# Attention stage: a wait before the low queries, copies of the heads' outputs on two engines, 14 of 16 units scored from parts

### What does this kernel compute?

```python
scores = jnp.einsum('bqhd,bkhd->bhqk', q, k_all) * SCALE
scores = jnp.where(valid[:, None, None, :], scores, -1e+30)
probs = jax.nn.softmax(scores, axis=-1)
o = jnp.einsum('bhqk,bkhd->bqhd', probs, v_all)
return jnp.einsum('bse,de->bsd', o.reshape(bsz, seqlen, HQ * D), Wo)
```

### Which lines change?

`WHOLE` falls from five units of a pair to two. GpSimd issues the gathers of values ahead of the low queries of the same step, and the low queries wait also for a count of `scores_done`. The odd banks of the outputs are always copied by VectorE, with a semaphore of their own; ScalarE keeps the even ones. Before, VectorE copied only banks 2 and 3 of the very last pair.

```diff
-        WHOLE = (0, 6, 7, 8, 9)
+        WHOLE = (6, 8)
...
+        odd_outs_kept = sem("a_odd_outs_kept")
...
                 pool.wait_ge(q_hi_made, group_count(tile, unit) + 1)
+
+                wait(pool, scores_done, unit_count(tile, unit) - 1)
                 nc.gpsimd.tensor_tensor(q_lo[:, slot, first:last, :], q_seq[par][:, h + first:h + last, :],
...
-            pipeline(pool, TILES, UNITS, [(low_queries, HK - QUERIES_AHEAD), (load_values, HK // 2)])
+            pipeline(pool, TILES, UNITS, [(load_values, HK // 2), (low_queries, HK - QUERIES_AHEAD)])
...
-            def keep_last_outs(tile, unit):
...
+            def keep_odd_outs(bank):
+
+                def keep(tile, unit):
+                    if unit % PAIR != PAIR - 1:
+                        return
+                    dve.wait_ge(pv_done, unit_count(tile, unit) + 1)
+                    if unit % UNITS == PAIR - 1:
+
+                        wait(dve, folded_done, tile + unit // UNITS)
+                    if isinstance(tile, int) and (tile, unit, bank) == (0, PAIR - 1, 1):
+
+                        dve.wait_ge(w_hi_made, IN_HEADS)
                     for half in range(2):
-                        dst, src = heads_of(bank, BPT - 2 + half, half)
+                        dst, src = heads_of(bank, unit // HK % BPT - 1 + half, half)
                         ins = nc.vector.tensor_copy(dst, src)
-                    ins.then_inc(outs_kept, 1)
...
+                    ins.then_inc(odd_outs_kept, 1)
+                return keep
...
+            pipeline(dve, TILES, UNITS, [(await_scores, HK), (mask_and_max, HK), (invert, HK + 1), (low_keys, HK - 2), (normalise, HK + 1), (scale_weights, 0), (low_weights, 0), (make_constants, 0)] + [(keep_odd_outs(bank), HK + 4 + bank) for bank in range(1, OG, 2)])
...
-                    if last_visit(tile, unit) and bank >= OG // 2:
-                        return
...
-            pipeline(act, TILES, UNITS, [(keep_folded, HK + 8), (first_folded, HK), (keep_turned, HK + 3)] + [(keep_outs(bank), HK + 4 + bank) for bank in range(OG)]
+            pipeline(act, TILES, UNITS, [(keep_folded, HK + 8), (first_folded, HK), (keep_turned, HK + 3)] + [(keep_outs(bank), HK + 4 + bank) for bank in range(0, OG, 2)]
...
-                    wait(pe, outs_kept, (pair_count(tile, unit) - 1) * OG + i + 1)
+                    wait(pe, odd_outs_kept if i % 2 else outs_kept, (pair_count(tile, unit) - 1) * (OG // 2) + i // 2 + 1)
...
-                pe.wait_ge(outs_kept, (t + 1) * (UNITS // PAIR) * OG)
+                pe.wait_ge(outs_kept, (t + 1) * (UNITS // PAIR) * (OG // 2))
+                pe.wait_ge(odd_outs_kept, (t + 1) * (UNITS // PAIR) * (OG // 2))
```

More of the change, by code:

```diff
@@ L1035, in low_weights @@
                                         part_of(w[f"{name}_hi"], name, at).bitcast(F32), ALU.subtract).then_inc(w_lo_made, 1)
-            def keep_last_outs(tile, unit):
-                if not last_visit(tile, unit):
-                    return
-                dve.wait_ge(pv_done, unit_count(tile, unit) + 1)
-                for bank in range(OG // 2, OG):
+            def keep_odd_outs(bank):
[7 more added lines that the diff above has]
+                        dve.wait_ge(w_hi_made, IN_HEADS)
                     for half in range(2):
-                        dst, src = heads_of(bank, BPT - 2 + half, half)
+                        dst, src = heads_of(bank, unit // HK % BPT - 1 + half, half)
                         ins = nc.vector.tensor_copy(dst, src)
-                    ins.then_inc(outs_kept, 1)
-            pipeline(dve, TILES, UNITS, [(await_scores, HK), (mask_and_max, HK), (invert, HK + 1), (low_keys, HK - 2), (normalise, HK + 1), (scale_weights, 0), (low_weights, 0), (make_constants, 0), (keep_last_outs, HK + 4)])
+                    ins.then_inc(odd_outs_kept, 1)
+                return keep
+            pipeline(dve, TILES, UNITS, [(await_scores, HK), (mask_and_max, HK), (invert, HK + 1), (low_keys, HK - 2), (normalise, HK + 1), (scale_weights, 0), (low_weights, 0), (make_constants, 0)] + [(keep_odd_outs(bank), HK + 4 + bank) for bank in range(1, OG, 2)])
         @block.scalar
```

### What does the profiler show before the change?

One profiled execution on the slowest core, in us unless ns is written; L12 is line 12 of the kernel. 1 busy time (PEld: TensorE's weight loads), 2 busy tenths in 40 slices (PEclk: granted clock), 3 DMA queues, 4 the chain that ended last, 5 costly groups with the idle time before them and its releaser, 6 DMA issues. The chain is left out here.

```text
span 2058.7 us, 51070 instructions
## 1 busy us (share of the span) xinstructions
PE 2004.1 (97%) x15056; PEld 1816.5 (88%) x15056; DVE 1593.6 (77%) x4871; ACT 1580.7 (77%) x3838; POOL 769.9 (37%) x955
## 2 busy tenths in 40 slices
PE   7999999999998999999999999999999999998998
PEld 6888888888887999999999999999999999998997
DVE  2678787777767877878878878878878878875997
ACT  4378888888877887888887887888888878875564
POOL 0067666666663333333332333332332332330000
PEclk9999999999998999999999999999999999999999
DMA  6644434433367877877977878888878888781111
GB/s 188 186 137 127 121 113 127 124 113 103 103 184 236 279 266 251 296 267 250 296 264 257 290 260 268 279 263 276 271 264 283 265 261 292 255 284 50 42 52 47
DMA packets 344560, 426.60 MB, mean 207 GB/s; under 512 B 31953, under 2 KB 279633, under 8 KB 344466
## 3 DMA queue, kind: packets, MB, share of 16 engines
q1 hardware_dynamic: 307072, 292.95, 45.6%
q0 software_dynamic: 36288, 132.14, 19.0%
q10 hardware_dynamic: 1106, 0.38, 0.1%
HBM read 370.68 MB, written 54.67 MB: 207 GB/s over the span
## 5 line engine op out<-in xcount | busy, mean ns | idle before, releaser
L992 DVE CUSTOM_DVE_ANT_0 scored<-scores,mask_rows 128x544 f32<-128x544 f32 x512 | 368.0, 719 | 228.7 <-issue 215.9
L1191 PE MATMUL outs<-probs_t,v_seq 128*128 128x128 f32 x4096 | 541.2, 275 | 1.0 <-DMA v_seq<-in_v_cache,rows_now 1.0
L1191 PEld LDWEIGHTS outs<-probs_t,v_seq 128*128 128x128 f32 x4096 | 497.9, 192 | 1.3 <-issue 1.2
L954 POOL TENSOR_TENSOR q_lo<-q_seq,q_hi 128x256 fp32r<-128x256 f32 (+2 forms) x128 | 142.4, 1113 | 763.5 <-ACT q_hi L1079 763.5
L1057 ACT ACTIVATE probs<-scored,top 128x544 f32<-128x544 f32 x512 | 383.3, 749 | 15.0 <-DVE top L992 12.3
L1086 ACT ACTIVATE probs_t<-cached_t 128x512 f32<-128x512 f32 x512 | 301.5, 589 | 67.2 <-PE cached_t L1172 65.9
L1172 PE MATMUL cached_t<-ident,probs 128*128 128x128 f32 x2048 | 308.6, 273 | 0.1
L945 POOL DMA_INDIRECT v_seq<-in_v_cache,rows_now x252 | 251.6, 998 | 69.2 <-issue 69.2
L1011 DVE TENSOR_TENSOR k_lo<-k_seq,k_hi 128x544 fp32r<-128x544 f32 x352 | 265.6, 755 | 5.8 <-ACT k_hi L1068 5.8
L1068 ACT ACTIVATE k_hi<-k_seq 128x544 fp32r<-128x544 f32 x352 | 229.5, 652 | 51.2 <-PE scores L1158 51.2
L665 POOL TENSOR_TENSOR roped<-straight,crossed 128x512 f32<-128x512 f32 x160 | 206.3, 1289 | 161.6 <-DVE straight L601 121.4
(11 more groups left out here) (181 smaller groups left out, 3521.9 us busy)
## 6 DMA issues: line engine op xcount, KB each, us to landing
k_seq<-in_k_turned SPq DMA_DIRECT2D x1024, 128.0 KB, 4.2
q_kept<-x_in SPq DMA_DIRECT2D x128, 256.0 KB, 2.3
q_seq<-q_kept SPq DMA_DIRECT2D x64, 512.0 KB, 6.2
mask_rows<-mask_rows_kept SPq DMA_DIRECT2D x64, 272.0 KB, 7.0
v_seq<-in_w_turned SPq DMA_DIRECT2D x48, 256.0 KB, 3.7
v_kept<-x_in SPq DMA_DIRECT2D x128, 64.0 KB, 2.4
v_seq<-in_wo_turned SPq DMA_DIRECT2D x16, 512.0 KB, 4.1
k_kept<-x_in SPq DMA_DIRECT2D x32, 256.0 KB, 2.3
```

The costliest lines, as they stand in the source:

```text
L992: nc.vector.tensor_tensor_reduce(scored[:, unit % 2, :], scores[:, FIRST:LAST], mask[par][:, :], -SCALE, 3.0e38, ALU.add, ALU.min, top[:, ...
L1191: ins = nc.tensor.matmul(outs[:, i, quad * P:(quad + 1) * P], v_seq[par][:, c, h * D:(h + 1) * D], probs_t[:, unit % 2, c, :], start=(c == ...
```

### How fast was the old version?

| | |
|---|---|
| median of 3 runs | 2057.89 us (2055.65 to 2059.12) |
| the profiled execution | 2060.57 us, span 2058.7 us, granted TensorE clock 0.992 |
| busy over the span | PE 97%, PEld 88%, DVE 77%, ACT 77%, POOL 37% |
| 380 to 1744 us (most of the attention stage), of 1364.0 us | PE 1338.0, DVE 1078.0, ACT 1115.1, POOL 529.4 us busy |
| ScalarE's copies of one bank (two, timeline near 1222 us) | 0.66 us |
| low keys on VectorE, L1011 | x352, mean 755 ns |
| high keys on ScalarE, L1068 | x352, mean 652 ns |

### What was predicted before the run?

The prediction took TensorE to bound the attention stage: 2057.9 - 17.3 (TensorE's own work) - 8 (fewer stalls) = about 2032.5 us. It predicted 2032 us, between 2014 and 2052 us.

### Did it help?

New time over old: 1.0099, so slower.

The changed kernel takes 2078.20 us (median of 4 runs, 2074.05 to 2082.26) against 2057.68 us for the kernel before: a ratio of 1.0099 with a 95% interval of 1.0086 to 1.0112. It is 20.5 us slower; 2032 us were forecast. The profiled execution took 2074.05 us.

The account below looks back on a forecast made before the run.

Parts of the forecast that it names:

- TensorE's own saving: Attention stage, scores on TensorE: 96 of 512 units turn from whole to split, 0.18 us each, 17.3 us off.
- Less disturbance of VectorE by GpSimd's low queries: VectorE's steps beside low queries: part of the 0.37 us per group goes, taking 8 us off TensorE's stalls.
- 26 us of idle TensorE: Attention stage: TensorE is busy for 1338.0 of 1364.0 us, so only about 26 us are idle.
- The added wait starts the low queries only when the scores of the unit two before the group are done: Low queries on GpSimd: start some 0.8 us later, beside the masking and low keys, not beside the normalising.
- The copies of two banks of outputs by VectorE: Steps where units 6 and 8 need no low keys: two copies a pair, about 0.66 us each, steps still about 2.0 us.
- a VectorE without light steps: VectorE sets the pace: 47 + 42 us more on it, net +30 - 17 us, about 2071 us; chance of slower 0.08.

### Why was the prediction wrong?

It forecast 2032 us, 26 us faster; the change measured 20.5 us slower. **The main cause is that unit 0 of each pair of sequences is now scored from parts: with that unit alone put back to whole, the kernel took 2037.74 us, 0.9905 of the kernel before, instead of 2078.20 us, 1.0099 of it.** A unit scored from parts needs low keys from VectorE and high keys from ScalarE some steps ahead. Unit 0's low keys now meet GpSimd's low queries, once a pair of 16 units, and its high keys are wanted before they are loaded, once a tile of 32; both stop TensorE. (An interval, below, is the mean time from VectorE's masking of one unit to that of the next. Units are numbered in the tile, and units 0 and 16 are both "unit 0" of a pair. A group is four units whose low queries are made at once.)

- **TensorE's own saving (a whole unit 2.25 us, a split one 2.07, 96 of them: 17.3 us): right in size.** The interval of unit 9, newly split, fell from 2.25 to 2.09 us. TensorE's busy time fell by 15.7 us.
- **Less disturbance of VectorE by GpSimd's low queries (8 us, a guess out of 26 us of idle TensorE): there, but not where the prediction read it.** The step it read was the one ahead of unit 2 of a pair. There nothing was gained: the intervals of units 2 and 3 were 2.39 + 2.00 us and are 2.09 + 2.37. The gain came from groups that it did not show: units 10 and 11 fell from 2.93 + 2.00 to 2.09 + 2.37 us, unit 14 from 2.67 to 2.09. With unit 0 whole the kernel is 21 us under the kernel before, of which 64 x 0.18 = 11.5 us are TensorE's saving; about 10 us are left, from which the cost of the copies (below) is already taken. So 8 us was near the net amount by luck. The 26 us themselves are of 380 to 1744 us, but the first masking is at 625.84 us and the last at 1869.84: between these TensorE was idle for 22.5 us.
- **The step that failed: "The added wait starts the low queries only when the scores of the unit two before the group are done", and then beside masking and low keys, for which no price was set.** The prediction read this off one group and took it for all 128. GpSimd waited for these scores ahead of 66 groups only. For the others, once a sequence of eight units, it issues the four gathers of values first; they cannot begin until TensorE has weighed the old values, and they end after the wait would have let the low queries go. Where the wait decides, the low queries begin 0.04 us after the masking does, and low keys beside them take 1.02 instead of 0.70 us. Ahead of unit 15 they begin 0.71 us after it in 10 of 14 tiles and 1.4 us in 4, and unit 0's low keys take 1.73 and 2.42 us. The interval of unit 15 goes from 2.00 to 3.27 us. With the low queries moved between the third and the fourth gather, all else as in the change, the kernel took 2045.84 us, 0.9936 of the kernel before. With them ahead of all gathers it took 2089.37 us (1.0144): the collision went, but the values came late and TensorE waited for them 21 times in 800 us, up to 2.0 us.
- **What the prediction left out: with unit 0 split, the next sequence's keys are wanted earlier.** ScalarE makes the high keys three units ahead; while unit 0 was whole the first were those of unit 1. SyncE issues 16 page loads one after another, a little over 0.5 us each; the last has gone out about 11.9 us after the masking that frees the buffer starts, ScalarE wants the keys 15.2 us after it, and in the tiles with a wait it gets them after 15.6 to 17.9 us. It waited 20.3 us in the profiled execution, up to 2.8 us at a time. How much of the lateness is issuing and how much landing was not separated. The turned probabilities, which ScalarE copies behind the keys, came late with them and held TensorE. The interval of unit 31 went from 1.84 to 3.82 us. With half the page loads of a sequence made one load of as many bytes, these waits fell to 2.7 us and the kernel took 2067.43 us, 1.0037 instead of 1.0099: 13 us.
- **The copies of two banks of outputs by VectorE "fall into the two steps in which units 6 and 8 need no low keys, so each step still costs it about 2.0 us": half right.** In one of the two steps they fall together with a normalising held by the low queries, and the interval of units 7 and 23 is 2.60 instead of 2.19 us. With the copies on ScalarE again the kernel took 2068.35 us, 1.0036: they cost 13 us, not nothing. The prediction's own rival, a VectorE without light steps, named this part; but VectorE is 81% busy and does not set the pace on average. It fails in single steps.

The costs do not add up to the loss, and need not: the kernel with fewer key loads and the one without VectorE's copies each gained 13 us, the one with the low queries a gather earlier 34 us, of a loss that is 20.5 us net of the savings. The last two share the steps ahead of units 7 and 23, which go to 2.19 us in either. In a shorter pair the keys come later in it (with the copies gone, the interval at unit 31 rose from 3.82 to 4.31 us), so one remedy feeds another's wait. What a kernel with all three remedies would take was not tried, nor was one without the added wait.

### What carries over to other kernels?

Where engines walk the same units in a fixed order, cost a change step by step over a whole period, not from an average step: one step that overflows costs its excess each time, and slack elsewhere did not pay it back here, where there is one buffer of scores between the engines. When a unit changes its kind, follow every engine that then has work ahead of it, back to the load that feeds it: the first unit after a load is the worst one to give a longer lead. And where a helper engine has its order changed, ask what the work moved to the front waits for, and where the work behind it then lands.

### What did the hardware show?

- VectorE's subtraction with two SBUF inputs (the low keys, 0.70 us alone) and GpSimd's (the low queries, 1.28 us alone for 512 columns) held each other up. With GpSimd's recorded 0.84 us ahead, VectorE's took 1.02 us; with it 0.16 us ahead, 1.73 us; GpSimd's kept its 1.28 to 1.30 us, and VectorE's ended 0.6 us after it each time.
- Which one waits turns on very little. In the kernel before, the two were recorded within 0.1 us of each other in two steps of a tile, each with the same outcome in 15 tiles. In the first (1120.32 us GpSimd, 1120.33 us VectorE) VectorE's took 0.70 and GpSimd's 1.86 us; in the second (1157.29 and 1157.36 us) GpSimd's took 1.29 and VectorE's 1.80 us.
- When GpSimd's came directly behind a gather it was not held even where it was recorded later: VectorE's, 0.52 us ahead of it, took 2.42 us. A small normalising (0.24 us alone) that began 0.59 us ahead of such low queries took 1.66 us. Without a gather in front, VectorE's recorded 0.3 us ahead took 0.71 us, and GpSimd's (256 columns) 1.00 instead of 0.73 us. Why the gather makes this difference was not tested.
- The gathers themselves did not hold VectorE: low keys beside them took 0.70 us.
- The masking, which reads its scores from PSUM, was not lengthened beside the low queries (0.72 us with or without them).
